# Second graph stage: one exponential of the larger logit, two heads in the halves of the array

**Profile.** One profiled execution on the slowest core, in us unless ns is written; L12 is line 12 of the kernel. 1 busy time (PEld: TensorE's weight loads), 2 busy tenths in 40 slices (PEclk: granted clock), 3 DMA queues, 4 the chain that ended last, 5 costly groups with the idle time before them and its releaser, 6 DMA issues.

```text
span 983.8 us, 13315 instructions
## 1 busy us (share of the span) xinstructions
PE 792.5 (81%) x4106; PEld 579.9 (59%) x4106; DVE 506.2 (51%) x1259; ACT 294.2 (30%) x593; POOL 131.0 (13%) x117
## 2 busy tenths in 40 slices
PE   4788778998999799958957999848799797479990
PEld 1343336786677658734746889727556353368880
DVE  5788785345445535561231222248838987323334
ACT  0456544513342333303011111101027681013220
POOL 4000001010101101040021000050004700320004
PEclk9998999999999999987957989969799899579995
DMA  9900001000300110030113534440002000177712
GB/s 345 330 1 0 0 1 43 1 1 0 129 1 1 59 71 0 1 129 0 55 64 118 192 130 155 171 139 1 0 1 87 1 1 0 38 242 261 240 40 80
DMA packets 31911, 76.87 MB, mean 78 GB/s; under 512 B 2931, under 2 KB 22262, under 8 KB 27894
## 3 DMA queue, kind: packets, MB, share of 16 engines
q1 hardware_dynamic: 29942, 70.99, 20.3%
q0 software_dynamic: 1920, 5.25, 1.7%
HBM read 61.17 MB, written 15.06 MB: 77 GB/s over the span
## 4 chain that ended last, share of the span: by engine, by line
PE 56%; DVE 23%; issue 6%; POOL 5%; DMA 4%; ACT 3%; DVEq 2%; ACTq 1%; SPq 0%; POOLq 0%
PE mps L1252 32%; PE gps L1547 8%; PE gps L1252 4%; DVE normed L766 4%; PE mps L1630 3%; PE gps L1324 2%; DVE arena L1124 2%; POOL expert_in L474 2%; DVE arena L881 2%; PE gps L1287 2%; DVE graph L833 1%; PE mps L1258 1%; DVE arena L885 1%; POOL rstd L406 1%; DMA graph<-expert_in 1%
## 5 line engine op out<-in xcount | busy, mean ns | idle before, releaser
L1252 PE MATMUL mps<-q_T,ff_w 128*128 128x128 f32 x800 | 102.2, 287 | 5.4 <-issue 3.7
L1252 PEld LDWEIGHTS mps<-q_T,ff_w 128*128 128x128 f32 x800 | 99.4, 202 | 11.8 <-issue 10.8
L1547 PE MATMUL gps<-ff_w,att_T 128*128 128x256 f32 x400 | 92.6, 380 | 0.0
L881 DVE TENSOR_TENSOR arena<-arena 128x640 f32<-128x640 f32 x55 | 52.3, 963 | 76.0 <-ACT arena L591 64.8
L1252 PE MATMUL mps<-normed_T,ff_w 128*128 128x512 f32 (+1 forms) x288 | 84.9, 451 | 5.1 <-DVE normed_T L777 3.1
L1252 PE MATMUL mps<-ff_w,arena 128*128 128x256 f32 x360 | 79.0, 380 | 4.3 <-ACT arena L529 4.3
L1547 PEld LDWEIGHTS gps<-ff_w,att_T 128*128 128x128 f32 x400 | 73.4, 191 | 8.6
L1324 PE MATMUL gps<-graph 125*128 125x512 bf16 x352 | 66.8, 323 | 14.0 <-DVE graph L833 8.6
L1252 PEld LDWEIGHTS mps<-ff_w,arena 128*128 128x128 f32 x360 | 68.0, 190 | 14.3 <-ACT arena L529 5.3
L1264 PE MATMUL mps<-zero_b 125*128 125x512 bf16 x139 | 39.8, 446 | 44.1 <-DMA expert_in<-normed,slot_i 24.9
L405 POOL TENSOR_SCALAR var_eps<-mv 128x5 f32<-128x5 f32 x15 | 3.9, 258 | 525.5 <-DVE mv L762 521.7
(11 more groups left out here) (297 smaller groups left out, 1222.4 us busy)
## 6 DMA issues: line engine op xcount, KB each, us to landing
ff_w<-in_moe_w SPq DMA_DIRECT2D x16, 1024.0 KB, 7.0
ff_w<-in_moe_w SPq DMA_DIRECT2D x32, 512.0 KB, 4.5
ff_w<-in_ff_w SPq DMA_DIRECT2D x8, 1024.0 KB, 11.1
expert_out<-arena SPq DMA_DIRECT2D x36, 128.0 KB, 1.7
mix_w<-in_mix_w SPq DMA_DIRECT2D x4, 1024.0 KB, 4.9
expert_in<-arena SPq DMA_DIRECT2D x1, 3456.0 KB, 21.7
expert_out<-arena SPq DMA_DIRECT2D x1, 3456.0 KB, 30.2
graph<-expert_in SPq DMA_DIRECT2D x1, 2432.0 KB, 10.4
```

The costliest lines, as they stand in the source:

```text
L881: dve.tensor_tensor(p1[:, i, :], p1[:, i, :], p2(i), ALU.max).then_inc(S["prob2_taken"], 1)
L1252: ins = pe.matmul(out[:, c:c + w], lhsT, rhs[:, c:c + w], start=(n == 0), stop=(n == len(pairs) - 1))
L1547: ins = pe.matmul(gps[:, 512:512 + D], hid_chunk[:, j, :], wd[:, j, :], start=(j == 0), stop=(j == J - 1))
```

**Starting point.**

- median of 3 runs: 984.26 us (983.62 to 984.9)
- the profiled execution: 985.51 us, span 983.8 us
- TensorE busy: 792.5 us (81%)
- VectorE busy: 506.2 us (51%)
- ScalarE busy: 294.2 us (30%)
- Pool busy: 131.0 us (13%)
- mean granted TensorE clock: 0.906
- chain that ended last, by engine: PE 56%, DVE 23%, issue 6%, POOL 5%, DMA 4%, ACT 3%

**Computes.**

```python
def _L1_gnn_ref(x, W_u, b_u, W_v, src, dst):
    s_u = x @ W_u.T + b_u
    s_v = x @ W_v.T
    e = s_u[src] + s_v[dst]
    e = jnp.where(e >= 0, e, 0.2 * e)
    m = jax.ops.segment_max(e, dst, num_segments=n_nodes)
    e_exp = jnp.exp(e - m[dst])
    denom = jax.ops.segment_sum(e_exp, dst, num_segments=n_nodes)
    probs = e_exp / denom[dst]
    xh = x.reshape(n_nodes, head_dim, num_heads)
    msg = xh[src] * probs[:, None, :]
    return jax.ops.segment_sum(msg, dst, num_segments=n_nodes).reshape(n_nodes, dim)
...
xn = _layernorm(x, axis=-1)
x = x + _L1_gnn_ref(xn, ...) + _L1_mix_ref(xn[None], ...)[0]
```

**Patch.**

- The logits are formed on VectorE: the larger of (spread row of s_v - m, plus 0.8 s_u as a scalar) and (spread row of 0.2 s_v - m); ScalarE then makes one exponential per tile with 0.2 s_u as its bias. The second row is first copied from PSUM to SBUF by ScalarE.
- The values to be spread are split into three bf16 parts (VectorE), turned to rows by five bf16 products each and copied to `head_rows` (ScalarE); a head's row is then two bf16 products with a matrix that picks its three parts.
- Two heads are aggregated together, one in output partitions 0 to 63, one in 64 to 127; one copy, one turn (five full 128x128 transposes) and one keep serve both. There are four buffers of probabilities.
- The counts of tiles 0 and 1 go to Pool, as a minimum and a product; tiles 2 to 4 stay on VectorE.
- The mixer's last normalisation ends on VectorE; Pool adds its constant parts ahead.

```diff
+        head_prob = [arena[:, 0:NT, :], arena[:, 2 * NT:3 * NT, :], arena[:, NT:2 * NT, :], no_edge]
+        POOL_TILES = 2
 @block.gpsimd
+            link(pool.tensor_tensor(x_mix[:], x_mix[:], xn_tok[:], ALU.add))
+            pool.tensor_tensor(x_mix[:], x_mix[:], row("m_b2", 0)[:, None, :].broadcast_to([P, NT, D]), ALU.add)\
+                .then_inc(S["mix1_base"], 1)
...
-            pool.wait_ge(S["mix1_normed"], 1)
-            link(pool.tensor_tensor(normed[:], normed[:], row("m_g2", 0)[:, None, :].broadcast_to([P, NT, D]), ALU.mult))
-            link(pool.tensor_tensor(normed[:], normed[:], row("m_b2", 0)[:, None, :].broadcast_to([P, NT, D]), ALU.add))
-            link(pool.tensor_tensor(normed[:], normed[:], xn_tok[:], ALU.add))
-            pool.tensor_tensor(normed[:], normed[:], x_mix[:], ALU.add).then_inc(S["mix1_added"], 1)
+            for h in range(HEADS):
+                for i in range(POOL_TILES):
+                    pool.wait_ge(S["exp_ready"], NT * (GAT + h) + i + 1)
+                    p1 = head_prob[h % 4][:, i, :]
+                    link(pool.tensor_scalar(p1, p1, 1.0, None, ALU.min))
+                    pool.tensor_tensor(p1, p1, count_src[:, i, :], ALU.mult).then_inc(S["prob_pool"], 1)
 @block.scalar
+            def keep_low(h):
+                act.wait_ge(S["hr2_filled"], h + 1)
+                if h >= 2:
+                    act.wait_ge(S["logit_ready"], NT * (h - 1))
+                act.activation(low_row[h % 2], bank(4), ACT.Copy).then_inc(S["low_kept"], 1)
+
+            def head_exponentials(h):
+                for i in range(NT):
+                    act.wait_ge(S["logit_ready"], NT * h + i + 1)
+                    p1 = head_prob[h % 4][:, i, :]
+                    act.activation(p1, p1, ACT.Exp, bias=su2[:, i, h:h + 1]).then_inc(S["exp_ready"], 1)
...
+            for h in range(1, HEADS):
+                keep_low(h)
+                head_exponentials(h)
+                if h % 2 == 0:
+                    keep_pair(h // 2 - 1)
+            keep_pair(HEADS // 2 - 1)
 @block.vector
+            def split(value, u):
+                link(dve.tensor_copy(parts[:, u, :, 0, :], value[:]))
+                link(dve.tensor_tensor(rest[:], value[:], parts[:, u, :, 0, :], ALU.subtract))
+                link(dve.tensor_copy(parts[:, u, :, 1, :], rest[:]))
+                link(dve.tensor_tensor(rest[:], rest[:], parts[:, u, :, 1, :], ALU.subtract))
+                return dve.tensor_copy(parts[:, u, :, 2, :], rest[:])
...
+            def head_logits(h):
+                dve.wait_ge(S["hr1_filled"], h + 1)
+                dve.wait_ge(S["low_kept"], h + 1)
+                if h == 2:
+                    dve.wait_ge(S["down_filled"], BANKS * (DEPTH + 1))
+                if h >= 4:
+                    dve.wait_ge(S["hagg_filled"], h // 2 - 1)
+                for i in range(NT):
+                    ins = dve.scalar_tensor_tensor(out=head_prob[h % 4][:, i, :], in0=gps[:, 0:NP], scalar=su8[:, i, h:h + 1],
+                                                   in1=low_row[h % 2], op0=ALU.add, op1=ALU.max)
+                    ins.then_inc(S["logit_ready"], 1)
+
+            def head_counted(h):
+                for i in range(POOL_TILES, NT):
+                    dve.wait_ge(S["exp_ready"], NT * (GAT + h) + i + 1)
+                    p1 = head_prob[h % 4][:, i, :]
+                    dve.scalar_tensor_tensor(out=p1, in0=p1, scalar=1.0, in1=count_src[:, i, :],
+                                             op0=ALU.min, op1=ALU.mult).then_inc(S["prob_ready"], 1)
...
+            for h in range(2, HEADS):
+                head_logits(h)
+                head_counted(h - 1)
+                if h % 2 and h >= 3:
+                    keep_pair(h // 2 - 1)
+            head_counted(HEADS - 1)
+            keep_pair(HEADS // 2 - 1)
 @block.tensor
+            def spread_head(h, u, out):
+                for c, w in ((0, 512), (512, P)):
+                    ins = pe.matmul(out[:, c:c + w], pick_head[:, h, :], head_rows[:, u, c:c + w], start=True, stop=True)
+                return ins
...
+            def head_aggregate(p):
...
                 for s in range(NT):
-                    pe.wait_ge(S["prob_ready"], NT * (GAT + h) + s + 1)
+                    if s < POOL_TILES:
+                        pe.wait_ge(S["prob_pool"], POOL_TILES * (2 * p + 1) + s + 1)
+                    else:
+                        pe.wait_ge(S["prob_ready"], NT * GAT + (NT - POOL_TILES) * (2 * p + 1) + s - POOL_TILES + 1)
                     for c, n in ((0, 512), (512, P)):
-                        ins = pe.matmul(mps[0:DH + 1, c:c + n], xh[:, s, h, :], head_prob[h % 2][:, s, c:c + n],
-                                        start=(s == 0), stop=(s == NT - 1))
+                        for u in range(2):
+                            h = 2 * p + u
+                            at = (s * HEADS + h) * (DH + 1)
+                            ins = pe.matmul(mps[64 * u:64 * (u + 1), c:c + n], xh_flat[:, at:at + 64], head_prob[h % 4][:, s, c:c + n],
+                                            start=(s == 0), stop=(s == NT - 1), tile_position=(0, 64 * u))
...
+            head_shifts(1)
+            for p in range(HEADS // 2):
+                if p + 1 < HEADS // 2:
+                    head_shifts(2 * p + 2)
+                head_aggregate(p)
+                if p + 1 < HEADS // 2:
+                    head_shifts(2 * p + 3)
+                head_turn(p)
```

More of the change, by code:

```diff
@@ L197, in build @@
         hs2 = sb("hs2", [P, NT, HEADS])
+        su8 = sb("su8", [P, NT, HEADS])
+        ident_b = sb("ident_b", [P, P], BF16)
+        parts = sb("parts", [P, 3, NT, 3, HEADS], BF16)
+        rest = sb("rest", [P, NT, HEADS])
         flat = lambda ap: ap.rearrange("p a b -> p (a b)")
@@ L216, in build @@
         comb_T = row1
-        head_T = k_exp[0:DH + 1, 0, :]
+        head_T = k_exp[:, 0, :]
+        low_row = [row1[:], k_exp[:, 1, :]]
+        head_rows = flat(gat_in[:])[0:3 * HEADS, 0:3 * NP // 2].bitcast(BF16).rearrange("p (u n) -> p u n", u=3)
+        pick_head = flat(gat_h[:])[0:3 * HEADS, 0:HEADS * P // 2].bitcast(BF16).rearrange("p (h n) -> p h n", h=HEADS)
         x_chunk = flat(q_T[:])[:, 0:D]
@@ L224, in build @@
         picked = [a[:, 0:2 * NT * D].rearrange("p (s t d) -> p s t d", s=2, t=NT) for a in x_all]
-        head_prob = [arena[:, 0:NT, :], arena[:, NT:2 * NT, :]]
-        head_prob2 = arena[:, 2 * NT:3 * NT, :]
+        head_prob = [arena[:, 0:NT, :], arena[:, 2 * NT:3 * NT, :], arena[:, NT:2 * NT, :], no_edge]
         hidden2 = arena[:, NT:NT + 4, :]
         heads = lambda ap: ap[:, 0:NT * HEADS * (DH + 1)].rearrange("p (t h c) -> p t h c", t=NT, h=HEADS)
-        xh = heads(gat_w[:].rearrange("p l k d -> p (l k d)"))
+        xh_flat = gat_w[:].rearrange("p l k d -> p (l k d)")
+        xh = heads(xh_flat)
         head_sum = heads(mix_w)
@@ L283, in build @@
                  "comb_ready combT_filled combT_kept moe_bias_filled out_ready dve_step act_step pool_step "
-                 "uv_filled uv_ready hrow_filled hmax_done hshift_ready hr1_filled hr2_filled hr1_used xh_ready prob2_taken "
-                 "down_kept mix1_normed mix1_added hagg_filled hagg_kept hT_filled hT_kept qk_min qk_exp qk_ready qk_filled num_filled "
+                 "uv_filled uv_ready pick_ready su_turned su_rows hs_turned hs_rows hrow_filled hmax_done hshift_ready hr1_filled hr2_filled low_kept logit_ready prob_pool xh_ready prob2_taken "
+                 "down_kept mix1_base hagg_filled hagg_kept hT_filled hT_kept qk_min qk_exp qk_ready qk_filled num_filled "
                  "num_kept moe_bias_kept "
@@ L433, in _ @@
                                     pattern=[[DH, P // DH], [0, DH]], channel_multiplier=-1))
+            pool.tensor_copy(ident_b[:], ident[:])
             pool.memset(gat_h[:, :, D:D + 1], 1.0)
@@ L475, in exchange @@
                                                 None).then_inc(S["scattered"], 16)
+                if m == 0:
+                    link(pool.memset(pick_head, 0.0))
+                    for u in range(3):
+                        ins = pool.affine_select(out=pick_head, in_=pick_head, compare_op=ALU.not_equal, fill=1.0, base=-u * HEADS,
+                                                 pattern=[[-1, HEADS], [0, P]], channel_multiplier=1)
+                        if u < 2:
+                            link(ins)
+                    ins.then_inc(S["pick_ready"], 1)
                 if m == 1:
@@ L693, in _ @@
             normT_half(nth, normed_T[:, 1, :])
+            act.wait_ge(S["su_turned"], 1)
+            act.activation(head_rows[:, 0, :], bank(4)[0:3 * HEADS, :], ACT.Copy).then_inc(S["su_rows"], 1)
             act.wait_ge(S["qk_min"], 1)
@@ L704, in _, with keep_pair @@
             normT_half(nth, att_T[:, 1, :], col("m_g1", 0, 1), col("m_b1", 0, 1))
[L706 to L711, removed]
-                for i in range(NT):
[L713 to L721, removed]
```

(113 more changed lines are left out.)

**Forecast.** TensorE was taken to bound the head loop before, Pool and VectorE together after: from near 748 us, eight heads at 7 us plus about 6 end at 810 instead of 823, 13 to 14 us less. Predicted 970 us, between 957 and 984.

**After the run.** Change in run time: +1.2%.

The changed kernel takes 996.67 us (995.34 to 998.62), against 984.58 us before on the same chip: a ratio of 1.0119 with a 95% interval of 1.0102 to 1.0136. It is 1.2% slower, little but clear of the noise. The profiled execution took 996.15 us, its mean granted TensorE clock was 0.882.

The account below looks back on a forecast made before the run.

Parts of the forecast that it names:

- the eight heads were forecast at 56 us: Head loop: eight heads at 7 us each, beginning with Pool near 748 us and ending near 804.
- What follows the last of Pool's counts: End of the head loop: the last pair's product, copy, turn and keep add about 6 us, giving 810 instead of 823.
- TensorE bounds the loop before: Second graph stage's head loop before the change: aggregation, spreading two rows and turning take TensorE some 8.35 us a head.
- The two halves of the array run side by side: Aggregation: two heads share one aggregation in the array's halves; if these overlap, TensorE falls to under 5 us a head.
- The rival that they do not overlap: Aggregation: the two halves do not overlap at a low clock; kernel 987 us; slower given 0.10 in all.
- the forecast four fifths: Spreading of rows on TensorE: four fifths or more removed, as two bf16 products replace five f32 ones.
- The loop then takes about 7 us a head: Head loop after the change: about 7 us a head, set by Pool and VectorE together.
- VectorE needs 8 x 0.76 = 6.1 us a head: VectorE in the head loop: five logits and three counts a head at 0.76 us each, 6.1 us.
- half of the counts collide with Pool: VectorE's counts, with two SBUF operands, exclude Pool's instructions: about half of the 2.3 us of counts a head collide.
- Two tiles on Pool cost at most 6.4 us a head: Pool in the head loop: two instructions on two tiles, 1.6 us each by estimate, at most 6.4 us a head.
- The rows ahead of the loop gain 4 us: Ahead of the head loop: the spread rows save about 4 us, the bf16 splits give back about 2.
- The strongest way to the other side: Head loop: Pool serial with all counts, 8.7 us a head, or halves not overlapping; kernel 987 us; slower given 0.10.

**Why the prediction was wrong.**

A gain of 14 us, to 970 us, was predicted, with 957 to 984 as the range; the change costs 12 us (996.67 against 984.58 us). The main cause is the order of two queues. TensorE spreads the two rows of an odd head, and ScalarE copies the second of them to SBUF (the low row), behind the aggregation of the pair before. That aggregation waits for Pool's and VectorE's counts, and the odd head needs nothing of it. VectorE, which cannot form the odd head's logits without its rows, stands still for it ahead of heads 3, 5 and 7: 6.31, 4.57 and 4.44 us. With the rows put ahead of the aggregation and the pair's copy behind the odd head's exponentials, all else left (below: the order mended), the kernel took 983.00 us (ratio to the kernel before 0.9983, 0.9970 to 0.9997). That removes 13.4 us, a little more than was lost. With all counts on VectorE, the same reordering took the kernel from 998.70 to 979.57 us. Each half of it alone, that of TensorE (1004.32 us) or of ScalarE (999.20 us), gained nothing.

The waiting is about half of what the forecast missed. From Pool's first count to its last, the eight heads were forecast at 56 us and took 76.1 us (748.30 to 824.43); with the order mended they took 63.2 us. So 12.9 us of the 20.1 too many are the waiting, and 7.2 us are the work of a head, 7.9 us instead of the 7 forecast. What follows the last of Pool's counts took 8.8 us instead of 6.

Point by point:

- *TensorE bounds the loop before, 8.35 us a head.* Right: the heads' aggregations begin 8.35 us apart (748.55, 756.91, 765.26), and TensorE was busy 77.5 of 89 us. The exception is 6.3 us, near 780, in which it waited for VectorE's counts beside the mixer's norm on Pool.
- *The two halves of the array run side by side, and TensorE falls to under 5 us a head.* Right on the overlap: the two products of a pair of halves start 0.00 to 0.03 us apart, and at a granted clock of 1.00 (2.4 GHz) a tile of two heads takes 1.08 us (from one tile's start at 828.79 to the next at 829.87), where one head alone took 1.10 before. The rival that they do not overlap is refuted. The Trainium skill, TensorEngine Tiling (Array Packing), section Theoretical Speedup, gives up to twofold where a dimension is at most 64; the trace agrees for f32 products of 64 columns. The 5 us were missed: TensorE was busy 12.36 us in a pair, 6.2 us a head, at a granted clock of 0.67. The spreading fell less than the forecast four fifths too, from 2.43 us a head to 0.71 us at a granted clock of 1.00 and 1.25 us at 0.50. Even so VectorE had more to do, 8 us a head.
- *The loop then takes about 7 us a head, set by VectorE and Pool together.* This is the step that failed. It added up what each engine has to do for a head and let the longest lead, as if the next head could always start: it put the waiting between the engines at nothing. The measured 20.6 us a pair (794.50 to 815.12) is 16.2 us of VectorE's work and 4.4 us of waiting in a round that goes through three engines: odd head's counts, last tiles of the aggregation (4.89 us), rows and low row (1.5 us), next odd head's logits. A sum of busy times cannot show such a round. It is read from the order in which each engine's instructions are issued.
- *VectorE needs 8 x 0.76 = 6.1 us a head, and half of the counts collide with Pool.* Mis-sized: two of the three counts of most heads meet Pool (1.97 and 1.33 us, the third 0.81 us), so three take 3.96 us instead of 2.3; five logits take 4.04 us, so VectorE needs 8.0 us a head. Even with the order mended, a pair takes 16.5 us against 16.7 before. This is why that run only equals the kernel before.
- *Two tiles on Pool cost at most 6.4 us a head, and relieve VectorE.* They cost 1.80 + 1.53 + 2.38 + 1.64 = 7.4 us and relieve it of nothing: five counts on VectorE alone take 3.75 us, three beside Pool 3.96. With all counts on VectorE and the order mended the kernel took 979.57 us, 3.4 us less than with the order alone; 3.2 us of that is the mixer's norm, which no longer meets Pool. With the old order, taking Pool out gained nothing (998.70 us): five tiles of aggregation instead of three then stood in the round.
- *The rows ahead of the loop gain 4 us and the bf16 splits give 2 back.* Net 0.4 us were gained instead of 2 (88.5 to 88.1 us from the turn of the input to the norm's statistics). One small subtraction of a split met Pool's adds and took 2.52 us for 40 columns, as this row of the groups by line in the changed kernel has it:

```profile
L1159 DVE TENSOR_TENSOR rest<-su,parts 128x40 f32<-128x40 f32 x1 | 2.5, 2524 | 0.0
```

- *The strongest way to the other side: Pool serial with all counts, or halves that do not overlap, 987 us.* The direction was right, but neither of the two made it. Pool and the counts are indeed nearly serial, but that alone would only have made the kernel equal to the one before, as the run with the mended order shows. The waiting made it slower.

Two parts stay open. The granted clock fell from 0.94 to 0.65 in the 89 us around the loop, in which TensorE's busy time fell from 77.5 to 47.4 us. The last pair's four tiles took 6.65 us, and 4.55 us in the run with the mended order, where the granted clock was 1.00 there (0.52 in most of those 6.65 us). Some 1.5 to 2 us a pair thus go to the clock, and part of what the reordering gained, 2.1 us at the last pair, came with a higher one. A run that filled the waits with products of zeros was slower (1003.59 us), as the products stood in the path themselves (5.71, 2.05 and 2.48 us in one pair), so the clock's share in the whole was not isolated. And no run came to the predicted 970 us: the best, all counts on VectorE and the order mended, took 979.57 us, with 7.9 to 8.2 us a head.

**What to carry to other kernels.**

When a change makes two items share one step, follow one item through the program order of every engine: what stands in each queue between its start and the step it does not need. A sum of busy times per item gives only the floor; add the longest round through the queues, and note that all queues in it must be reordered together (one alone cost 3 to 8 us here, both gained 13). Work moved from VectorE to Pool held up VectorE's instructions with two operands in SBUF here and left those with one there as they were, so price it by rows in which the two run together.

**What the runs showed of the hardware that was not expected.**

Three VectorE counts with both operands in SBUF, beside Pool's minimum and product, take 3.96 us, five without Pool 3.75 us: what Pool takes over is lost in full. Logits, with one operand in PSUM, take 4.05 us for five with Pool or without. The Trainium skill, SBUF — State Buffer, section Who interferes with whom, says that a VectorE instruction with two SBUF operands contends with a Pool instruction that reads SBUF, and that one with at most one SBUF operand, outside the two-port performance modes, does not. The traces agree with both. Pool suffers too: its minimum of 640 columns takes 1.80 us beside the logits and 2.38 us beside the counts.
